# Attention scores with the keys as weights and a block-diagonal q, and the slots of a step dealt anew

## The edit

- A unit of turned scores is one product of 512 columns: the plain `k_stack` is the weight and a new block-diagonal `q_diag` is what streams, with all four heads in one product. Before, it was two products of 256 columns or four of 128, with blocks of `k_diag` as weights. `q_diag` has two buffers, `k_stack` three instead of one; four more DMAs of 128 KB a step (`spread_q`) fill `q_diag`, the copy of zeros into the shift rows goes, and the shift goes into `q_diag`.
- The order of units in a group changes: first and second are now the two diagonal blocks, third the block that needs no mask.
- Slots: `LAG` is 8 instead of 7; layernorm statistics of a batch are taken in slot 9 of the step before, their root there in slot 10, and z is made in slot 1 instead of 7, its turn in slot 5 instead of 8; z2 is made in slot 6 instead of 5; turned maxima come before the scores of their slot instead of after the weighing, one slot later; `heads_out` and the copy of turned maxima come before the slot's exp. The expert tiles begin one slot later.
- Room: several buffers now share memory with others, and GpSimd has ten more clears of 128x1024 in the first steps and a few fewer small ones; `gates` is loaded later. The two products per batch that scale and shift rows for the experts go without an intermediate buffer.

The core of the diff:

```diff
 ROWS = 32
 WAYS = ROWS // DK
 UNITS = 3 * GROUPS
-LAG = 7
+LAG = 8
 EXPERTS, HID = 8, 512
 HC = HID // P
 NTILES = B * TILES
@@ 
 
 
 USES = {
-    0: [('sh3', -1)],
-    1: [('attnT', -2), ('kr', 1)],
+    1: [('sh3', -1), ('attnT', -2), ('kr', 1)],
     2: [('qr', 1)],
-    3: [('wo', -2), ('sh0', 0)],
-    6: [('sh1', 0)],
-    7: [('z2T', -2)],
-    8: [('zT', 2), ('v', 1)],
-    9: [('router', -2), ('sh2', 0)],
+    3: [('wo', -2)],
+    4: [('sh0', 0)],
+    5: [('zT', 2)],
+    7: [('sh1', 0), ('z2T', -2)],
+    8: [('v', 1)],
+    9: [('router', -2)],
+    10: [('sh2', 0)],
     11: [('heads0', -1), ('heads1', -1)],
 }
 MISC = [use for slot in sorted(USES) for use in USES[slot]]
-BANK = {'sh3': 2, 'attnT': 0, 'kr': 1, 'qr': 2, 'wo': 1, 'sh0': 0, 'sh1': 0, 'zT': 0, 'z2T': 1, 'v': 2,
+BANK = {'sh3': 2, 'attnT': 0, 'kr': 1, 'qr': 2, 'wo': 1, 'sh0': 0, 'sh1': 0, 'zT': 2, 'z2T': 1, 'v': 2,
         'router': 1, 'sh2': 0, 'heads0': 0, 'heads1': 1}
 
-RESIDUAL_AT, NORMALISE_AT, LOGITS_AT = 4, 5, 10
-NORMALISE_NEXT_AT = 7
-
-
-TILES_AT = 8
+RESIDUAL_AT, NORMALISE_AT, LOGITS_AT = 4, 6, 10
+STATISTICS_AT, ROOT_AT = 9, 10
+
+
+TILES_AT = 9
 TILES_IN = 2 * UNITS - TILES_AT
...
@@ 
         after_q = sb("after_q", [P, 2 * GROUPS * T])
         q_stack = [q_stacks[:, n] for n in range(2)]
         k_diag = [k_diags[:, n] for n in range(2)]
-        k_stack = sb("k_stack", [P, GROUPS, T], F32R)
-        zero_row = sb("zero_row", [8, T], F32R)
+        k_stacks = sb("k_stacks", [P, 3, GROUPS, T], F32R)
+        k_stack = [k_stacks[:, n] for n in range(3)]
+        with nc.sbuf_tensor("q_diags", [P, 2, GROUPS, 4, T], F32R) as q_diags:
+            pass
+        after_e = sb("after_e", [P, 2 * GROUPS * 4 * T])
+        q_diag = [q_diags[:, n] for n in range(2)]
         maxima = sb("maxima", [P, TILES, HEADS])
         shifts = sb("shifts", [P, 2, TILES, P], F32R)
         shift_t = [sb(f"shift_t{n}", [8, T], F32R) for n in range(2)]
...
@@ 
 
                     if s.has(1):
                         s.wait(sp, S["k_stacked"], 1, 48, 48)
+                        s.wait(sp, S["max_mm"], -1, UNITS, UNITS)
                         if s.t == -1:
                             sp.wait_ge(S["ones_in"], 16)
-                            sp.wait_ge(S["zeroed"], 9)
+                            sp.wait_ge(S["zeroed"], 8)
                         if s.t == 0:
-                            sp.wait_ge(S["zeroed"], 18)
+                            sp.wait_ge(S["ones_in"], 48)
+                            sp.wait_ge(S["zeroed"], 22)
                         for w in range(4):
                             at = slice(ROWS * w, ROWS * (w + 1))
-                            sp.dma_start(k_diag[(s.t + 1) % 2][at, :, w, :].bitcast(F32), k_stack[at].bitcast(F32)).then_inc(S["k_spread"], 16)
-
+                            sp.dma_start(k_diag[(s.t + 1) % 2][at, :, w, :].bitcast(F32), k_stack[(s.t + 1) % 3][at].bitcast(F32)
+                                         ).then_inc(S["k_spread"], 16)
+
+                def spread_q():
+
+                    if s.has(1):
+                        s.wait(sp, S["stacked"], 1, STACKED, STACKED)
+                        s.wait(sp, S["score_mm"], -1, UNITS, UNITS)
+                        if s.t == -1:
+                            sp.wait_ge(S["zeroed"], 18)
+                        if s.t == 0:
+                            sp.wait_ge(S["zeroed"], 26)
+                        for w in range(4):
+                            at = slice(ROWS * w, ROWS * (w + 1))
+                            sp.dma_start(q_diag[(s.t + 1) % 2][at, :, w, :].bitcast(F32), q_stack[(s.t + 1) % 2][at].bitcast(F32)
+                                         ).then_inc(S["q_spread"], 16)
+
+                if s.t == 0:
+
+                    sp.wait_ge(S["zeroed"], 14)
+                    for n in range(1, 3):
+                        sp.dma_start(shift_rows_of(k_stack[n]), rows[:].rearrange("p n r -> p (n r)")[0:8, 0:GROUPS * T].rearrange(
+                            "p (g t) -> p g t", g=GROUPS)).then_inc(S["ones_in"], 16)
                 stack_k()
                 stack_q_high()
                 spread_k()
                 stack_q_low()
+                spread_q()
                 if s.t == B - 1:
                     pad(0)
...
+                pool.wait_ge(S["zeroed"], 10)
                 for n in range(2):
                     nc.gpsimd.memset(v_wide[n][:, :, :, DK:DK + 1], 1.0).then_inc(S["zeroed"], 1)
                 nc.gpsimd.memset(chosen[:], 0.0).then_inc(S["zeroed"], 1)
+                nc.gpsimd.memset(k_stacks[:, 1:3].bitcast(F32), 0.0).then_inc(S["zeroed"], 1)
+                for g in range(GROUPS):
+                    nc.gpsimd.memset(q_diags[:, 0, g].bitcast(F32), 0.0).then_inc(S["zeroed"], 1)
                 for g in range(GROUPS):
                     nc.gpsimd.memset(k_diags[:, 1, g].bitcast(F32), 0.0).then_inc(S["zeroed"], 1)
+
+            def clear_second():
+
+                for g in range(GROUPS):
+                    nc.gpsimd.memset(q_diags[:, 1, g].bitcast(F32), 0.0).then_inc(S["zeroed"], 1)
                 nc.gpsimd.memset(euler[:], math.e).then_inc(S["consts_in"], 1)
                 for g in range(2):
                     nc.gpsimd.memset(jump_base[:, g, 0:EXPERTS - 1], float(CAP[g])).then_inc(S["consts_in"], 1)
...
@@ 
                         rope_sum(0, "qr")
                     if n == 5 and s.t == -1:
                         clear_rest()
+                    if n == 5 and s.t == 0:
+                        clear_second()
                     if n == 8 and s.has(-1):
                         if s.t == 1:
                             pool.wait_ge(S["loaded_o"], 48)
...
+                        nc.gpsimd.tensor_tensor(rows_b, rows_b,
                                                 gate[:, 3 * D:4 * D].rearrange("p (o d) -> p o d", o=1).broadcast_to(wide),
                                                 ALU.add).then_inc(S["rows_done"], 1)
-                    if n == 2 and s.has(2):
-                        s.wait(pool, S["eps_done"], 2, 1, 1)
-                        s.wait(pool, S["z_done"], 1, 2, 2)
+                    d = 2 if s.t < 0 and n == 2 else 3 if s.t >= -1 and n == ROOT_AT else None
+                    if d and s.has(d):
+                        s.wait(pool, S["eps_done"], d, 1, 1)
+                        s.wait(pool, S["z_done"], d - 1, 2, 2)
                         nc.gpsimd.tensor_tensor(rstd[:], var_eps[:], half_s[:], ALU.pow).then_inc(S["rstd_done"], 1)
                     if s.sorts() and s.t < B and n in SORT_AT:
...
@@ 
                         s.wait(act_e, shift_in[g % 2], d - 1, 2 * SHIFTED, 2 * SHIFTED)
                     nc.scalar.activation(shift_t[g % 2][:], misc[BANK[f"sh{g}"]][0:8, 0:T], ACT.Copy).then_inc(S["shift_out"], 1)
                     s.wait(act_e, S["shift_out"], d, 4, g + 1)
-                    act_e.dma_start(shift_rows_of(q_stack[(s.t + d) % 2])[:, g, :], shift_t[g % 2][:].bitcast(F32)).then_inc(shift_in[g % 2], 16)
+                    s.wait(act_e, S["q_spread"], d, SPREAD, SPREAD)
+                    act_e.dma_start(shift_rows_of(q_diag[(s.t + d) % 2])[0:2, g], shift_t[g % 2][:].bitcast(F32)).then_inc(shift_in[g % 2], 16)
 
                 def take_out(name, d):
 
@@ 
                                              bias=m[:, 2:3], scale=m[:, 3:4]).then_inc(S["h2_done"], 1)
 
                 for n in range(UNITS):
-                    outs = [(name, d) for name, d in USES.get(n - 1, []) if s.has(d)]
-                    for name, d in outs:
-                        if name[:2] == "sh":
+                    if n in HEADS_OUT_AT and s.has(HEADS_OUT_AT[n][1]):
+                        heads_out(*HEADS_OUT_AT[n])
+                    for name, d in USES.get(n, []):
+                        if name[:2] == "sh" and s.has(d):
                             take_out(name, d)
                     u, d = exp_unit(n)
                     if s.has(d):
                         exp(u, d)
-                    if n in HEADS_OUT_AT and s.has(HEADS_OUT_AT[n][1]):
-                        heads_out(*HEADS_OUT_AT[n])
-                    for name, d in outs:
-                        if name[:2] != "sh":
+                    for name, d in USES.get(n - 1, []):
+                        if name[:2] != "sh" and s.has(d):
                             take_out(name, d)
                     if n in (4, 5) and s.has(1):
                         high_part(5 - n)
...
@@ 
                         normalise(s, -2, x1[:, s.t - 2], moments2, rstd2, z2, "rstd2_done", "z2_done", "z2_tr")
                     if n == 6 and s.has(1):
                         low_part(0)
-                    if n == 1 and s.has(2):
+                    if n == 1 and s.t == -1:
                         s.slot_wait(dve, x_loaded, 2)
                         statistics(s, 2, x_in[s.t % 2], stats, moments, var_eps, "stats_done", "moments_done", "eps_done", "rstd_done")
                     if s.t == -1 and n == 7:
```

(74 more changed lines are left out.)

56 lines of the change are left out of this document (23 added, 33 removed).

## The computation

```python
h = _layernorm(x, axis=-1) * (1 + ca) + sa            # ca, sa from silu(c) @ wmod
q = _apply_rope(proj(WQ_w, WQ_b), cos, sin)           # proj: 16 heads of 8
k = _apply_rope(proj(WK_w, WK_b), cos, sin)
scores = jnp.einsum('bhqd,bhkd->bhqk', q, k) / jnp.sqrt(D_K)
scores = jnp.where(causal, scores, -jnp.inf)
attn = jax.nn.softmax(scores, axis=-1)
out = jnp.einsum('bhqk,bhkd->bhqd', attn, v)          # then Wo, gate, residual
h = _layernorm(x, axis=-1) * (1 + cb) + sb            # on the new x
x = x + gb * moe(h)                                   # 8 experts, top 2, width 512
```

## The kernel as it stood

| what | value |
|---|---|
| time, median of 3 (lowest to highest) | 586.28 us (584.28 to 586.44) |
| the profiled execution's own time; its span | 582.33 us; 580.5 us |
| busy over the span: TensorE, VectorE, ScalarE, GpSimd | 82%, 69%, 53%, 59% |
| DMA moved | 61.53 MB, mean 106 GB/s |
| TensorE busy in 100 to 150 us (a stretch of the steps) | 40.76 of 50 us |
| TensorE busy in 450 to 500 us (a stretch of the expert tiles) | 50.00 of 50 us |
| one GpSimd clear of 128x1024 float32 | 0.98 us (mean of 4) |

### One profiled run, no edit

One profiled execution on the slowest core, in us unless ns is written; L12 is line 12 of the kernel. 1 busy time (PEld: TensorE's weight loads), 2 busy tenths in 40 slices (PEclk: granted clock), 3 DMA queues, 4 the chain that ended last, 5 costly groups with the idle time before them and its releaser, 6 DMA issues.

```text
span 580.5 us, 13494 instructions
## 1 busy us (share of the span) xinstructions
PE 474.6 (82%) x3982; PEld 382.3 (66%) x3982; DVE 401.2 (69%) x1200; ACT 306.9 (53%) x878; POOL 344.6 (59%) x476
## 2 busy tenths in 40 slices
PE   2478889779779797887887887887999999999950
PEld 1346566556557565565565565566899999999940
DVE  6676788797896888888888969752455554446642
ACT  1014555445554544554554545554678788788740
POOL 5514354455863963873873864762487677556762
PEclk9879999999997999999999999986999999999995
DMA  5223522723623435435336354311123233235622
GB/s 143 75 64 103 139 79 71 208 79 106 188 79 107 135 109 140 119 110 155 105 107 165 86 113 128 90 34 48 47 73 80 77 102 98 73 89 168 193 55 99
DMA packets 71894, 61.53 MB, mean 106 GB/s; under 512 B 10329, under 2 KB 65245, under 8 KB 71824
## 3 DMA queue, kind: packets, MB, share of 16 engines
q1 hardware_dynamic: 65712, 51.15, 32.2%
q0 software_dynamic: 4544, 8.47, 4.4%
q10 hardware_dynamic: 1568, 1.05, 0.7%
HBM read 26.45 MB, written 13.04 MB: 68 GB/s over the span
## 4 chain that ended last, share of the span: by engine, by line
PE 58%; DVE 18%; issue 8%; ACT 4%; DMA 4%; POOL 3%; SPq 2%; ACTq 1%; DVEq 0%; POOLq 0%
PE ps_sc L1424 10%; PE ps_pv L1544 6%; PE ps_max L1432 6%; PE ps_pv L1432 5%; PE misc L1588 5%; DVE maxima L1246 4%; DVE z L939 3%; PE ps_sc L1517 3%; PE misc L1559 3%; PE misc L1526 2%; DVE low L1204 2%; PE ps_max L1492 2%; PE ps_max L1485 2%; PE ps_max L1487 2%; PE misc L1580 2%
## 5 line engine op out<-in xcount | busy, mean ns | idle before, releaser
L841 ACT ACTIVATE probs<-ps_sc 128x512 f32<-128x512 f32 x192 | 114.9, 599 | 118.7 <-PE ps_sc L1517 66.7
L1246 DVE TENSOR_REDUCE maxima<-ps_max 128x2 f32<-128x512 f32 (+1 forms) x192 | 131.3, 684 | 57.3 <-PE ps_max L1494 39.7
L708 POOL TENSOR_SCALAR_AFFINE_SELECT probs<-probs 128x512 f32<-128x512 f32 x128 | 81.9, 640 | 76.2 <-ACT probs L841 75.0
L695 POOL DMA_INDIRECT results<-after_k,row_in x78 | 77.8, 997 | 54.0 <-DVE after_k L1020 38.1
L805 ACT ACTIVATE after_k<-ps_sc,after_k 128x128 f32<-128x128 f32 x312 | 98.4, 374 | 0.3 <-PE ps_sc L1424 0.3
L1424 PE MATMUL ps_sc<-x_in,after_k 128*128 128x128 f32 x624 | 84.8, 280 | 2.5 <-DVE after_k L1013 2.2
L1424 PEld LDWEIGHTS ps_sc<-x_in,after_k 128*128 128x128 f32 x624 | 77.5, 195 | 3.3 <-issue 2.4
L655 POOL DMA_INDIRECT sorted_rows<-rows,slots x64 | 64.6, 1010 | 14.5 <-issue 7.5
L1513 PE MATMUL ps_sc<-q_stacks,k_diags 128*128 128x256 f32 x256 | 62.9, 328 | 1.3 <-DMA q_stacks<-shift_t 1.3
L1492 PE MATMUL ps_max<-k_diags,q_stacks 128*128 128x512 f32 x128 | 62.1, 485 | 1.7 <-DVE maxima L1246 1.7
L1013 DVE COPY after_k<-wfc_s 128x644 f32 x78 | 40.6, 520 | 30.2 <-issue 30.0
(11 more groups left out here) (157 smaller groups left out, 930.5 us busy)
## 6 DMA issues: line engine op xcount, KB each, us to landing
k_diags<-k_stack SPq DMA_DIRECT2D x64, 128.0 KB
gate_now<-gate_rows SPq DMA_DIRECT2D x16, 320.0 KB, 4.2
row_in<-sorted_rows SPq DMA_DIRECT2D x78, 65.0 KB, 1.8
k_stack<-high SPq DMA_DIRECT2D x32, 128.0 KB, 2.1
q_stacks<-high SPq DMA_DIRECT2D x32, 128.0 KB
x_in<-in_x SPq DMA_DIRECT2D x16, 128.0 KB, 3.0
k_stack<-low SPq DMA_DIRECT2D x16, 128.0 KB, 2.1
q_stacks<-low SPq DMA_DIRECT2D x16, 128.0 KB
```

The lines of the kernel that those rows point to most:

```text
L695: nc.gpsimd.indirect_dma_start(result_dram, bass.IndirectOffsetOnAxis(ap=row_in[m % RING][:, D + 1:D + 2].bitcast(U32), axis=0), y_out[m % ...
L708: nc.gpsimd.affine_select(four, four, [[0, 4], [1, P]], ALU.is_ge, 0.0, base=0, channel_multiplier=-1).then_inc(S["causal_done"], 1)
L841: nc.scalar.activation(probs[:, g % 2, c], ps_sc[u % 2][:], ACT.Exp, scale=SCALE).then_inc(S["exp_done"], 1)
L1246: nc.vector.tensor_reduce(to, of, AX, ALU.max).then_inc(S["max_done"], 1)
```

## A guess before measuring

The prediction took TensorE to pace the steps, with VectorE's 18.7 us a step limiting the gain. From 586.3 us it took 33 us over 15 steps and added 7 us for lag and clears: 560 us, range 546 to 582.

## Measured

New time over old: 0.939, so faster.

The kernel after takes 550.29 us (546.24 to 550.88) against 585.28 us for the kernel before on the same chip: a ratio of 0.939 (95% interval 0.934 to 0.944), 35 us less. The profiled execution has a span of 548.8 us.

The account below looks back on a forecast made before the run.

Parts of the forecast that it names:

- stops three times a step: In the steps, TensorE sets the pace and waits for z, the shifts and the last heads: 3.3 us a step.
- The products save 0.6 us a step: In the steps' score units, only the unit of four products shortens: 0.15 us for each of four groups, 0.6 us a step.
- VectorE's 18.7 us a step is the floor: In the steps, VectorE is busy 40.85 of 50 us, 18.7 us a step, and its work is unchanged.
- just over half of the 3.9 us: VectorE won't run without gaps, so of 3.9 us a step 2.2 us are counted, 33 us over 15 steps.
- One more slot of lag costs 1.9 us: Before the experts, one more slot of lag adds 22.85 / 12 = 1.9 us.
- half of the ten clears 5 us: In the first steps, ten more GpSimd clears of 0.98 us, half of them on the path, add 5 us.
- The other side: Four extra 128 KB copies, last in the in-order queue, come late every step and cancel the gain: 598 us; slower 0.11.

## Looking back

### Why the prediction was right, and where its sum was off

The forecast was 560 us (546 to 582); measured 550.29 us against 585.28, a ratio of 0.939 (0.934 to 0.944).

**The main cause: the new slots take away the waits at which TensorE stopped in every step, and a step fell from 22.20 to 19.86 us.** With the new slots alone and the old products the kernel took 561.6 us (ratio 0.960, 0.953 to 0.966), 25.6 us less than before. With the new products alone, their buffers and copies included, and the old slots it took 592.1 us (1.006, 1.004 to 1.009), so they gain nothing by themselves. On top of the new slots they give the remaining 10 us or so; it is not the number of products, since the kernel after with its products in pieces again took 550.6 us, and which of the operands, buffers, copies or the order of the blocks gives it stays open.

- *TensorE paces the steps and stops three times a step, 3.3 us in all.* Right. The wait for the next batch's z counts most: z moved alone in the old kernel gave 14.4 us, and z moved back alone in the new one cost 13.4 us. The waits for the turned maxima and the heads were worth 5.1 us when put back alone in the new kernel, and some 10 us where z was late too (574.5 against 563.7 us, in series on two chips, with executions from 570.5 to 580.7 us in the first).
- *The products save 0.6 us a step, for the units that were issued in four pieces.* That holds only where TensorE sets the pace, and is 0.44 us there: with the old slots a step without the router's top-two search, at full clock, took 21.86 us with pieces and 21.42 with whole products. In the new slots the pieces cost nothing, as TensorE has time to spare there. The Trainium skill ("TensorE: Matmul & The Clock Gate", "Step-by-step: what each phase is for") says that the next tile's weights load while the running product goes on. The trace of the kernel after agrees with that much: in 200 to 250 us products are busy 44.04 us and weight loads 27.93 us of the same 50.
- *VectorE's 18.7 us a step is the floor, so just over half of the 3.9 us comes, 2.2 us.* The size came true: 2.34 us a step, 32.7 us over 14 steps. The half was a judgement that no row gave, and to that extent luck. VectorE's floor is right as a limit of the steps with the search (19.42 of 20.71 us busy in one of them). Over 14 steps its work is only 17.6 us a step, and some of the others wait for the copies of k and q.
- *One more slot of lag costs 1.9 us and half of the ten clears 5 us.* Here the sum was mis-sized. The lag came as forecast: from the last residual sum of VectorE (one per step) to the end, the six kernels with a lag of eight took 160.3 to 160.7 us and the four with seven 158.5 to 158.7. The stretch just before got 2.2 us shorter, so the end as a whole did not change. The clears cost nothing that can be seen: with all ten of them but z in its old slots the first residual sum came at 75.0 to 76.9 us in three kernels, before the change at 77.52 (in a fourth, with the new products in pieces, at 80.2). In the kernel after it came 1.05 us later than before, and with only z moved in the old kernel, without one added clear, 3.4 us later; so that delay goes with the early z. In place of 7 us the two terms netted 1.
- *The other side: the four added copies come late at every step.* They did not. TensorE's waits for q at the head of a step rose from 2.5 to 16.6 us over the span, but 11.1 us of that lie between 15 and 85 us, and there the kernels without the added copies waited as long once z was early (13.5 us with z moved alone, 13.3 with all new slots and the old products). After 85 us the wait is 5.5 us in all, and for the shift writes themselves TensorE waited once in 180 to 360 us, 0.3 us.

Of the 10 us between the forecast and the median, 6 are these two terms. Most of the rest lies between the traced executions, whose spans are 31.7 us apart, and the medians, 35 us apart.

What the prediction left out is the clock. Where z comes late, TensorE's granted clock can fall behind the wait. With the new products and old slots every second step from the third to the eleventh, the one with the router's top-two search on VectorE, has a wait of some 3.1 us for z; then, in the one read closely, the clock is 0.53 over 9.5 us and the step takes 26.42 us. With scores eight slots behind and z2 one slot later the same kind of step has a wait of 2.0 us and takes 22.6 us at a clock of 1.00 in three cases, 24.0 and 24.2 us at 0.93 in the two others. The two kernels took 592.1 and 574.5 us. The kernel before stood close to this: one of its steps took 24.93 us at a clock of 0.86 and its like 22.84 at 1.00, each behind a wait of 2.3 to 2.4 us. The Trainium skill (same page, "HAM oscillation — how this bites in real kernels") says that waits between bursts of products can throw the clock back to its lower level again and again. The traces agree, here with waits for another engine: with the new products and old slots the mean clock was 0.81 in each of those five steps.

How much of the change's gain is clock was not run apart. Between the two traced executions it is little, for over the 14 steps the mean granted clock was 0.98 before and 0.99 after. In the new kernel with z moved back it counts: the same products kept TensorE busy 10.5 us longer over the 14 steps, at 0.94.

### What to carry to other kernels

In a pipeline of slots in program order, look for the instruction on the pacing engine that waits in every step for work that could have been done half a step earlier, and move the work, not the waiter. The gain ends where the next engine, or the copies between engines, fill the step. Fewer, longer products were worth here what the pacing engine's chain showed, and nothing where another engine or a copy set the pace. A wait on TensorE is priced with the clock of the stretch behind it.

### What the runs showed of the hardware

With the new products and the old slots a step without the search took 0.4 us less at full clock (21.4 instead of 21.8 us), and yet the kernel was 0.6% slower, because in the steps with the search the wait for z was longer and the clock fell behind it. After 3.14 us of waiting, with TensorE busy 5.04 of the 9.3 us up to the end of the wait, products of 512 columns took 0.78 us instead of 0.50, and the granted clock was 0.53 over 9.5 us. The shorter products did not lengthen the wait, since with the products in pieces it was as long (3.2 us). In that wait VectorE's two instructions for z took 1.43 us beside two masks of GpSimd, against 0.59 us in the kernel before; that the masks are the reason was not tried.

The length of the wait alone does not tell whether the clock falls. After waits of 2.0 us it stayed at 1.00 in some steps and had a mean of 0.93 in two others of the same kernel, and in another kernel it was 0.64 over the 9 us behind such a wait.
